# A two-layer graph network: 128 source rows in five chunks fetched one by one from SyncE

**Profile.** One profiled execution on the slowest core, in us unless ns is written; L12 is line 12 of the kernel. 1 busy time (PEld: TensorE's weight loads), 2 busy tenths in 40 slices (PEclk: granted clock), 3 DMA queues, 4 the chain that ended last, 5 costly groups with the idle time before them and its releaser, 6 DMA issues. The chain is left out here.

```text
span 1266.1 us, 22175 instructions
## 1 busy us (share of the span) xinstructions
PE 1056.9 (83%) x5367; PEld 792.7 (63%) x5367; DVE 877.5 (69%) x2351; ACT 567.0 (45%) x1525; POOL 856.6 (68%) x885
## 2 busy tenths in 40 slices
PE   0259777787878778784688999999999999999997
PEld 0147444455545455452456788888888888888876
DVE  7727644445354444432889999999999999999962
ACT  3100111111111111112456877777777777777753
POOL 2477777777777777773777777677677777767600
PEclk9998988988878888888679999999999999999999
DMA  8383554545455454545877877878887887887600
GB/s 243 122 222 105 158 172 139 156 132 159 139 152 146 143 157 132 159 141 173 286 254 238 249 231 236 255 235 238 244 244 232 249 245 232 243 250 229 204 19 21
DMA packets 119134, 240.01 MB, mean 190 GB/s; under 512 B 22290, under 2 KB 69043, under 8 KB 119016
## 3 DMA queue, kind: packets, MB, share of 16 engines
q0 software_dynamic: 53504, 164.28, 44.5%
q1 hardware_dynamic: 65512, 74.31, 18.8%
HBM read 213.32 MB, written 25.19 MB: 188 GB/s over the span
## 5 line engine op out<-in xcount | busy, mean ns | idle before, releaser
L555 POOL DMA_INDIRECT gather_region<-kv_tab,src_e x416 | 433.2, 1041 | 181.0 <-issue 114.0
L525 POOL DMA_INDIRECT gather_region<-h_tab,src_e x416 | 398.3, 957 | 144.4 <-issue 89.3
L1633 PE MATMUL ps<-gather_region,wide_region 128*128 128x256 f32 x832 | 267.0, 468 | 94.5 <-DMA gather_region<-h_tab,src_e 91.5
L1633 PEld LDWEIGHTS ps<-gather_region,wide_region 128*128 128x128 f32 x832 | 182.2, 233 | 172.8 <-issue 147.4
L1846 PE MATMUL ps<-wide_region,slot_region 128*128 128x264 f32 x832 | 210.7, 400 | 3.4 <-ACT slot_region L669 1.3
L1771 PE MATMUL ps<-final_region,slot_region 128*128 x1248 | 174.1, 284 | 24.9 <-DMA final_region<-q_tab 13.4
L1846 PEld LDWEIGHTS ps<-wide_region,slot_region 128*128 128x128 f32 x832 | 152.9, 193 | 33.8 <-issue 9.5
L1771 PEld LDWEIGHTS ps<-final_region,slot_region 128*128 128x128 bf16 x1248 | 122.3, 100 | 63.1 <-issue 34.5
L1219 DVE TENSOR_TENSOR wide_region<-gather_region,ps 128x512 f32<-128x512 f32 x208 | 139.0, 676 | 21.5 <-PE ps L1771 13.1
L1226 DVE TENSOR_REDUCE logits<-wide_region 128x16 f32<-128x512 f32 x208 | 137.3, 670 | 1.0
L665 ACT ACTIVATE wide_region<-iota_j,loc_e 128x128 f32<-128x128 f32 x416 | 132.2, 396 | 0.0
(11 more groups left out here) (293 smaller groups left out, 1191.3 us busy)
## 6 DMA issues: line engine op xcount, KB each, us to landing
final_region<-q_tab SPq DMA_DIRECT2D x78, 192.0 KB, 4.1
final_region<-loc_lin SPq DMA_DIRECT2D x104, 128.0 KB, 5.2
gather_region<-h_tab,src_e POOLq DMA_INDIRECT x416, 2.8
gather_region<-kv_tab,src_e POOLq DMA_INDIRECT x416, 4.3
ux_tab<-slot_region SPq DMA_DIRECT2D x25, 256.0 KB, 2.8
slot_region<-ux_tab SPq DMA_DIRECT2D x25, 256.0 KB, 4.9
kv_tab<-slot_region SPq DMA_DIRECT2D x25, 224.0 KB
q_tab<-slot_region SPq DMA_DIRECT2D x25, 192.0 KB, 2.8
```

Source lines behind the costliest of these rows:

```text
L525: pool.indirect_dma_start(G0[:, par * CT + j, :], None, h0_tab, bass.IndirectOffsetOnAxis(src_e[:, t:t + 1], 0)).then_inc(landed[(par * CT ...
L555: pool.indirect_dma_start(KV[:, par * CT + j, :], None, kv_tab, bass.IndirectOffsetOnAxis(src_e[:, t:t + 1], 0)).then_inc(landed[(par * CT ...
L1633: mm(one(sums_a(par), r[t]), A0[:, par, j, :], G0[:, par * CT + j, :], start=False, stop=True, skip_group_check=True).then_inc(S["l0_mm"], 1)
```

**Old kernel.**

| what | value |
|---|---|
| time, median of 3 runs | 1269.53 us (1268.22 to 1270.88) |
| profiled execution | 1267.95 us, of which the profile's span is 1266.1 us |
| TensorE busy, granted clock (mean) | 1056.9 us, 0.925 |
| VectorE busy | 877.5 us |
| ScalarE busy | 567.0 us |
| GpSimd busy | 856.6 us |
| indirect DMAs of layer 0 and of layer 1 | 416 and 416 |

**Reference program.**

```python
h = relu(layernorm(x))
x = x + (segment_sum((h @ W)[src] * edge_weight[:, None], dst, 3125) + b)
h = relu(layernorm(x))
x = x + transformer_layer(h, src, dst)      # q[dst] . k[src], softmax by dst, 8 heads, then Wo, norms, W1, W2
```

**Patch.** In chunks 6, 10, 14, 18 and 22 the gather of tile 15 is left out on GpSimd. TensorE copies the 128 row numbers of each of these five tiles into one partition of PSUM at chunk 1, and VectorE copies them to SBUF. SyncE then reads eight numbers at a time into registers and starts one DMA of one row (1 KB) for each: 32 rows ahead of the stores of each slot 0 to 19, so four slots fill one tile of 128 rows, in a buffer of two tiles. TensorE takes the tile from there. SyncE also waits, ahead of slot 0, until the row numbers are ready, and VectorE's waits on gathered pairs in layer 1 count the smaller totals.

```diff
+    XC = list(range(6, C - 1, 4))
+    XROWS = 32
...
+        at = [0]
+        SRCX = carve(FIN, at, [2 * TG * P], i32)
+        GX = carve(FIN, at, [2, D])
...
-        LANDED_A = 32 * (C // 2)
+        def landed_a(c, pair):
+
+            x = [k for k in XC if k % 2 == c % 2 and k <= c] if pair == CT // 2 - 1 else []
+            return 32 * (c // 2 + 1) - 16 * len(x)
+
...
+            row_regs = [sp.alloc_register(f"sp_row{k}") for k in range(8)]
+
+            def fetch_rows(n, part):
+
+                if part == 0:
+                    ge(sp, S["x_rows"], 16 * P * n)
+                    ge(sp, S["l0_mm"], CT * (XC[n - 2] + 1) if n > 1 else 0)
+                for r in range(XROWS * part, XROWS * (part + 1), 8):
+                    sp.load(row_regs, SRCX[0:1, n * P + r:n * P + r + 8])
+                    for i in range(8):
+                        q(GX[r + i:r + i + 1, n % 2, :], h0_tab[bass.ds(sp.snap(row_regs[i], min_val=0, max_val=N - 1), 1), :]
+                          ).then_inc(S["x_rows"], 16)
+
+            sp.wait_ge(S["b1_ready"], 3)
+            sp.wait_ge(S["masks_ready"], 1)
             for k in range(NC):
+                n, part = divmod(k, 4)
+                if n < len(XC):
+                    fetch_rows(n, part)
                 store_slot(k)
                 if k + 2 < NC:
                     load_x(k + 2)
...
+                    if j == CT - 1 and c in XC:
+                        continue
                     ge(pool, S["l0_mm"], t - 2 * CT + 1)
                     pool.indirect_dma_start(G0[:, par * CT + j, :], None, h0_tab,
...
+                for n in range(2):
+                    k = min(4, len(XC) - 4 * n) * P
+                    V.tensor_copy(SRCX[0:1, 4 * n * P:4 * n * P + k], bank(5 + n)[0:1, 0:k]).then_inc(S["b1_ready"], 1)
...
-                    mm(one(sums_a(par), r[t]), A0[:, par, j, :], G0[:, par * CT + j, :], start=False, stop=True,
+                        pe.wait_ge(landed[(par * CT + j) // 2], landed_a(c, j // 2))
+                    rows = G0[:, par * CT + j, :]
+                    if j == CT - 1 and c in XC:
+                        pe.wait_ge(S["x_rows"], 16 * P * (XC.index(c) + 1))
+                        rows = GX[:, XC.index(c) % 2, :]
+                    mm(one(sums_a(par), r[t]), A0[:, par, j, :], rows, start=False, stop=True,
...
+                pe.wait_ge(S["m_ready"], 5)
+                for n, c in enumerate(XC):
+
+                    t = CT * c + CT - 1
+                    mm(bank(5 + n // 4)[0:1, n % 4 * P:(n % 4 + 1) * P], ident[0:TP, t % TP:t % TP + 1],
+                       E3[0:TP, t // TP, 1:1 + P, 1], start=True, stop=True)
...
                 if k == 0:
                     pe.wait_ge(S["m_ready"], 5)
+                    pe.wait_ge(S["b1_ready"], 3)
```

More of the change, by code:

```diff
@@ L140, in gnn_two_layers @@
         assert at[0] <= S4
+        at = [0]
+        SRCX = carve(FIN, at, [2 * TG * P], i32)
+        GX = carve(FIN, at, [2, D])
+        assert len(XC) * P <= 2 * TG * P
         at = [0]
@@ L275, in gnn_two_layers @@
             loc_ready loc_st brk_ready brk_st lw_tr lw_ready head_tr rows8 masks_ready
-            weights_in wso_in bias_in rows_in final_in cols_in  w_done wst_ready  m_ready  b1_ready
+            weights_in wso_in bias_in rows_in final_in  w_done wst_ready  m_ready  b1_ready
             rowp   acc_clear
@@ L283, in gnn_two_layers @@
             cd_ready c_exp csel_ready cdiag_ready cs_done fac_ready df_ready ex_ready ab_ready a1_ready r_ready rden_ready
-             ag_done ag_added scaled z_ready
+             ag_done ag_added scaled x_rows z_ready
              f_rd f_att f_ap f_at f_wo f_y  f_mv  f_rs f_nm f_n1 f_np f_nt f_up f_relu     f_2
@@ L342, in _ @@
             with nc.allow_non_contiguous_dma(reason="columns of at most 1024 numbers"):
[L343 to L346, removed]
+                q(b1c[:, :], col_view(a["L1_gnn_b1"])).then_inc(S["wso_in"], 16)
+                q(g1c[:, :], col_view(a["L1_gnn_g1"])).then_inc(S["wso_in"], 16)
+                q(be1c[:, :], col_view(a["L1_gnn_be1"])).then_inc(S["wso_in"], 16)
+                q(bsc[:, :], col_view(a["L1_gnn_bskip"])).then_inc(S["wso_in"], 16)
             q(g2r[:, :], a["L1_gnn_g2"].partition_broadcast(P)).then_inc(S["rows_in"], 16)
@@ L1217, in products @@
                 ge(dve, S["logit_pairs"], U - 1)
-                dve.wait_ge(landed[par * CT // 2 + u], LANDED_A + 32 * (c // 2 + 1))
+                dve.wait_ge(landed[par * CT // 2 + u], landed_a(C - 2 + par, u) + 32 * (c // 2 + 1))
                 V.tensor_tensor(PR[:, u % 2], KV[:, par * CT + 2 * u:par * CT + 2 * u + 2, 0:D],
@@ L1631, in sums0 @@
                     if t % 2 == 0:
-                        pe.wait_ge(landed[(par * CT + j) // 2], 32 * (c // 2 + 1))
-                    mm(one(sums_a(par), r[t]), A0[:, par, j, :], G0[:, par * CT + j, :], start=False, stop=True,
+                        pe.wait_ge(landed[(par * CT + j) // 2], landed_a(c, j // 2))
[4 more added lines that the diff above has]
+                    mm(one(sums_a(par), r[t]), A0[:, par, j, :], rows, start=False, stop=True,
                        skip_group_check=True).then_inc(S["l0_mm"], 1)
@@ L1684, in weights_of_two @@
             def weights_of_two():
-                pe.wait_ge(S["wso_in"], 32)
+                pe.wait_ge(S["wso_in"], 96)
                 pe.wait_ge(S["rows8"], 5)
@@ L1697, in weights_of_two @@
                            start=(b == 0), stop=(b == 1))
-                pe.wait_ge(S["cols_in"], 64)
                 for b in range(2):
```

**Forecast.** GpSimd's gathers set the pace before; SyncE's row fetch was to fall behind 4.3 us in each of 20 slots, 86 us, less 25 us absorbed, so 61 us later: 1330 us, range 1263 to 1380 us.

**Effect.** Change in run time: +0.74%.

| what | before | after |
|---|---|---|
| time, median of 7 runs each | 1269.53 us (1267.56 to 1271.77) | 1279.98 us (1276.03 to 1280.65) |
| ratio after / before, 95% interval | | 1.0074 [1.0061, 1.0087] |
| profiled execution | 1267.95 us, span 1266.1 us | 1280.17 us, span 1278.2 us |

The change makes the kernel 10.5 us slower by the medians. The page's costliest groups show the gathers that the earlier trace rows showed, five fewer at the same cost of one, and a new group on TensorE: the matmuls of the fetched tiles, with 80.7 us of idle time before them.

A forecast was written before the change was run, and what follows sets the result against it.

The forecast's parts named there:

- a lag of SyncE of 86 us: SyncE in layer 0: falling behind by 4.3 us in each of 20 slots, 86 us before buffers absorb any.
- GpSimd sets layer 0's pace, and five gathers are worth up to 6.5 us: GpSimd's gathers: 1.3 us each with idle time; five fewer save at most 6.5 us if nothing else sets the pace.
- A row's issue starts 0.54 us after the last: SyncE's row fetch: issues with addresses from registers start 0.54 us apart, so 32 rows want 17.3 us.
- An eight-register load costs 0.8 us or more: SyncE's loads of row numbers: estimated at 0.8 us or more for eight registers, four loads 3.2 us in all.
- The sum per slot: SyncE's fetch for one slot takes 20.5 us, against 15.5 us free and 0.7 us by which its own issues shrink.
- The shortfall of SyncE: SyncE in each slot: 20.5 - 15.5 - 0.7 = 4.3 us more work than time.
- About 25 us are absorbed: Double-buffered results and x, and rows asked for about a slot before use, take 25 us off SyncE's lag.
- Late rows hold TensorE, late stores hold VectorE: Layer 0 beyond the absorbed lag: both engines are held, so the saved gathers count for nothing; 61 us remain.
- The way to the other side: SyncE: rows every 0.44 us or less, eight-register loads 0.5 us, fetch 16 us; 1263 us; chance of faster 0.17.
- The upper end of the range: SyncE's register loads: if each further register costs 0.2 us more, the kernel takes 1380 us.

**Why the forecast had the direction right and the size wrong.**

Main cause, shown: SyncE needs more time to issue its rows, stores and loads of a slot than GpSimd needs for sixteen gathers, 21.5 us against 20.0 us. At slot 19 it is 38.6 us late; the five slots without rows make up 26.3 us of that, and layer 1 starts 12.3 us later (600.25 against 587.92 us). With the same 640 transfers from fixed rows, which SyncE issues in 9.5 us a slot in place of 16.2, the kernel took 1262.75 us; with the rows from registers, 1279.98 us. The forecast was 1330 us, a lag of SyncE of 86 us less 25 us that the buffers absorb.

- **GpSimd sets layer 0's pace, and five gathers are worth up to 6.5 us.** Right. With the gathers out and no fetch the ratio was 0.9962 [0.9948, 0.9976], 4.8 us.
- **A row's issue starts 0.54 us after the last.** This step failed. It took the spacing of two stores with computed addresses for that of two rows. Eight rows on one load take 3.25 us from the first start to the last end, so they start (3.25 - 0.23) / 7 = 0.43 us apart, and 32 of them want 13.8 us and not 17.3. The trace's list of one line's instructions shows that a row's DMA instruction takes 0.23 us, where a store's row in the timeline shows 0.34 to 0.36 us (columns: ns min/median/max, first and last start us):

```profile
L443 SPq FUSED_REGOPS  x640: 44/44/50, 108.8 to 543.8; - x160
L443 SPq MOVE final_region<-h_tab x640: 29/29/38, 108.8 to 543.8; - x160
L443 SPq DMA_DIRECT2D final_region<-h_tab x640: 221/228/307, 108.9 to 543.9; - x160
```

- **An eight-register load costs 0.8 us or more.** Nearly right: about 0.9 us. A group of eight rows with its load takes (16.20 - 3.25) / 3 = 4.3 us; the step from a group's last row to the next group's first is then 4.3 - 3.0 = 1.3 us, of which a row's spacing is 0.4. The Trainium skill, "DMA: Bandwidth & Descriptors", section "Latency and other measured facts", gives such a load a floor of about 0.6 us and says that the compiler unrolls it by four to spread it; this trace lies above that floor with eight numbers.
- **The sum per slot.** 32 rows with four loads were put at 20.5 us; they take 4 x 4.3 = 17.3 us. What else SyncE does in a slot was put at 19.9 - 15.5 - 0.7 = 3.7 us and takes 21.5 - 17.3 = 4.2 us: the stores and the load of x did shrink, from 4.4 to 3.4 us (265.14 to 269.54 us before, 284.82 to 288.25 us after), but 0.8 us between the last row and the first store, where SyncE loads the slot's number into a register, had been counted as free time. The shortfall of SyncE was put at 4.3 us a slot; between slots 1 and 19 the stores come 393.2 / 18 = 21.8 us apart against 362.2 / 18 = 20.1 us before, 1.7 us a slot (151.75 to 544.95, and 144.21 to 506.37 us). With the 7.5 us that slot 1 is already late, the lag is 38.6 us and not 86. Of these 7.5 us, 3.3 stand at slot 0 already (128.99 against 125.65 us), where SyncE still waited 3.0 us for keys and values; what made slot 0 late isn't settled.
- **The direction hung on more than the spacing.** With 0.43 us for a row and everything else as forecast, the sum is 13.8 + 3.2 - 15.5 - 0.7 = 0.8 us a slot, 16 us in all, less than the 25 us taken off, and the forecast would have been faster. That the kernel is slower in spite of it comes from the terms above that were put too low: the load of the slot's number, 0.9 us in place of 0.8 for eight registers, and the start. So the direction came out in part by luck.
- **About 25 us are absorbed.** Near in size, 26.3 us, by luck, as the reason was half of it. Double buffers let SyncE run late, yet the recovery happens in the slots behind the last row: GpSimd has gathered ahead, and a slot then takes 10.4 to 12.4 us in place of 18.5 to 20.3, so each makes up 6 to 10 us until GpSimd's last gather. The amount is no constant of the kernel; it goes with the number of such slots. With the fifth chunk's rows gathered by GpSimd again, nine slots were left behind the last row, a lag of 30.7 us was gone after four of them, and the kernel took 1263.98 us, ratio 0.9949 [0.9932, 0.9965]. With loads of sixteen registers SyncE took 20.9 us a slot, the lag at slot 19 was 19 us, all of it was made up, and the kernel took 1264.89 us, ratio 0.9978 [0.9959, 0.9997].
- **Late rows hold TensorE, late stores hold VectorE.** Right in kind: TensorE waited 80.7 us for rows, and VectorE 62.9 us, though for the loads of x that stand behind the stores and not for the stores. With GpSimd gathering everything and SyncE fetching rows that nobody used, the ratio was 1.0035 [1.0015, 1.0054]: x loads and stores that come late are enough for a loss, and late rows are not needed for it. How the rest splits between late rows and late x isn't settled, as the two share one lag.

The way to the other side that the forecast named, rows every 0.44 us and cheap loads, came true in its first half: rows at 0.43 us. Had the loads cost 0.5 us in place of 0.9, four a slot, SyncE would have needed 19.9 us a slot, an estimate from 21.5 us; no run has such loads. The upper end of the range, 1380 us if each further register costs 0.2 us, doesn't follow from the forecast's own figures: seven further registers on 0.5 us make 1.9 us a load, 4.4 us a slot more and 88 us in all, behind 1330 us some 1418. The runs show nothing of the kind for a load: 0.9 us for eight registers and 1.4 for sixteen.

**What to carry to other kernels.**

Work moved to an idle engine's queue keeps pace only while that queue's whole program for one stage, issues and register loads and the waits between, is shorter than the stage of the engine that it relieves. Take the spacing of issues from the same kind of issue: 0.11 us too much for each of 640 rows is 70 us of forecast lag. Count the register loads in front of the old work too, as they cost time once the queue no longer waits there. And ask how much lag the stages behind the last extra piece can make up: here 19 and 30.7 us were made up and cost nothing, and of 38.6 us the last 12.3 were left and showed in the time. So the first remedy to try is to end the extra work some slots earlier.

**What the runs showed of the hardware.**

- An issue of a one-row DMA of 1 KB from SyncE starts every 0.43 us when its row comes from a register, and every (9.49 - 0.25) / 31 = 0.30 us when the address is fixed. The Trainium skill, "DMA: Bandwidth & Descriptors", section "Rules for kernel authors", advises to join many small transfers into a large one, since under 64 KB one pays mostly overhead. The trace agrees, and here the overhead is paid at SyncE's issue, 16.2 us for 32 KB, while the transfers themselves cost no measurable time (with fixed rows the ratio was 0.9962, the same as with no row fetched).
- A register load of sixteen numbers costs more than one of eight, about 1.4 us against 0.9: with sixteen rows to a load and 0.43 us a row, the 32 issues of a slot take 14.97 = 30 x 0.43 + 0.23 + one step of 1.8 us, of which 0.43 is a row's. Per number the larger load is still the cheaper one. A load of one register isn't the same everywhere: the step over it from the store of the queries to the load of x was 1.04 us before the change (268.16 to 269.20 us) and 1.34 us after it (286.57 to 287.91 us); why isn't settled.
